# A causal mask moved from VectorE to TensorE, and a layer normalization rewritten with statistics instructions

## The chip, the cores and the metric

The kernel runs on one core of one Trainium2 chip. The metric is the device time of one launch in microseconds (us); what is given is the median of the runs, with the lowest and the highest beside it. One more execution was profiled; all durations below come from that one.

## What is computed

A batch of 4 sequences of 1536 tokens (1024 made from patches, 512 of text), each of 64 numbers, goes through two blocks with a residual sum around each: an attention with relative positions over 4 heads, and a feed-forward block that looks up keys and values in product-key tables and then runs a causal attention over 8 heads. Cut to what the change touches:

```python
def _layernorm(x, axis=-1, eps=1e-05):
    m = jnp.mean(x, axis=axis, keepdims=True)
    v = jnp.var(x, axis=axis, keepdims=True)
    return (x - m) / jnp.sqrt(v + eps)

def _L0_ffn_ref(x, ...):                       # 8 heads of 64
    q = (x @ Wq).reshape(b, n, HEADS, DIM) * DIM ** (-0.5)
    kv_scores, indices = _pk(x, Wq_pk, pk_keys)            # top 16 of 4096 per head
    k = jnp.einsum('bnhk,bnhkd->bnhd', kv_scores, keys_table[ind])
    v = jnp.einsum('bnhk,bnhkd->bnhd', kv_scores, values_table[ind])
    sim = jnp.einsum('bihd,bjhd->bhij', q, k)
    sim = jnp.where(causal, sim, neg)
    attn = jax.nn.softmax(sim, axis=-1)
    ...

h = h + _L0_attn_ref(_layernorm(h, axis=-1), ...)
h = h + _L0_ffn_ref(_layernorm(h, axis=-1), ...)
```

The second `_layernorm` and the `jnp.where(causal, ...)` are what the change computes in another way.

## The kernel before

**Tiles and rows.** The 1536 tokens of a batch are 12 tiles of 128 tokens, so there are 48 tiles in all. After an opening the program walks over 48 rows, one a tile. A row r has 12 units: four `rel` units (the heads of the first attention for tile r+2) and eight `pk` units (the heads of the causal attention for tile r-1). Between them lie single steps for other tiles: `ln` (sums of the first attention's heads and the second normalization, tile r+2), `sim`, `top`, `next`, `cand`, `second`, `pick`, `weigh` (the key lookup), `hot`, `build`, `apply` (two of the eight heads' table sums done as products), `band` and `mix` (the other six heads' sums over rows that GpSimd gathers), `rot`, `store`.

**The order** is written out by hand in `row` and made into a pipeline by `pipelined`; every engine walks the same list of steps and takes its own part of each. In front of unit n's transposes ("turn") stands the fill of unit n+1. For the pk heads the steps just in front of a fill are: head 0: `store`, `hot`; head 1: `rot`, `band`, `second`; head 2: `second`, `soft`, `lows`, `hot`; head 3: `band`, `ln`, `hot`; head 4: `pick`, `hot`; head 5: `band`, `pick`, `hot`; head 6: `sim`, `pick`; head 7: `band`, `pick`, `weigh`.

**A pk unit.** TensorE (`fill_pk`) writes the scores of one head into one to three PSUM banks of 512 columns: first the tile's own block, which ends at the diagonal (128 to 512 columns, by the tile's place), then the earlier blocks. Each block raises `scores_ready`. VectorE (`greatest`) waits for the first block, adds the matrix `future` (0 up to the diagonal, a huge negative number beyond) to its last 128 columns (line 1077), drains, takes each block's row maximum (line 1083) and joins them (line 1087). ScalarE takes the exponential (line 843) and later copies what TensorE transposes (line 630); TensorE multiplies with the values (line 646).

**The `ln` step** on VectorE is `after_attention`: it joins the heads, adds bias and residual into `h1`, and calls `layer_norm`, which is also used 12 tiles at a time in the opening. For one tile this is 21 instructions, each with a drain behind it: sum, mean, difference, square, sum, variance, the bit trick for a first guess of the reciprocal root, three Newton steps of four instructions, and the product. Then `x2_ready` lets TensorE transpose the result.

**Gathers.** GpSimd issues 96 indirect DMAs a tile (line 506) in six groups of 16 into a ring of two buffers. It waits for `rows_free`, which ScalarE raises when it has copied a `mix` result (line 895); TensorE's `mix` (line 767) waits for a group to land.

fp32 products are two passes of the array with a weight load each, so a matmul of the program stands as two records in the trace; a transpose is one.

Of the kernel before, what the change touches and what calls it, by code (L numbers as in the profile page):

```python
# [11 lines left out]
ALU = mybir.AluOpType  # L12
# [37 lines left out]
def shape_constants():  # L50

    div = np.exp(np.arange(0, D, 2, dtype=np.float32) * np.float32(-np.log(10000.0) / D)).astype(np.float64)
    pos = np.arange(S, dtype=np.float64)
    ang = div[:, None] * pos[None, :]
    pe = np.concatenate([np.sin(ang), np.cos(ang)], 0).astype(np.float32)

    lo = div[:, None] * (S - 1 - pos)[None, :]
    up = div[:, None] * (-(pos + 2))[None, :]
    root = np.sqrt(float(D))
    rot = np.stack([np.concatenate([f, g], 0) / root for a in (lo, up)  # L60
                    for f, g in ((np.cos(a), np.cos(a)), (-np.sin(a), np.sin(a)))], 1).astype(np.float32)
    rot = np.ascontiguousarray(rot.reshape(D, 4, NT, P).transpose(2, 0, 1, 3))
    i, j = np.arange(P)[:, None], np.arange(P + 1)[None, :]
    upper = (j[:, :P] >= i + 2).astype(np.int32)
    seam = (j == i + 1).astype(np.int32)
    future = np.where(j[:, :P] > i, np.float32(LOWEST), np.float32(0)).astype(np.float32)

    own = np.zeros((P, 3, H1), np.float32)
    for h in range(H1):
        own[D + h * DH1:D + (h + 1) * DH1, :, h] = 1.0 / root  # L70
    offs = np.tile(np.repeat(np.where(np.arange(H2) < NG, np.arange(H2), 0).astype(np.float32) * NKV, TOPK), (P, 1))
    t = np.arange(P)[:, None]
    dense = np.concatenate([t // 32 == np.arange(4), t // TOPK == np.arange(8), t % 32 == np.arange(32),
                            t % TOPK == np.arange(TOPK), t // TOPK % 4 == np.arange(4), np.tile(np.arange(P), (P, 1))],
                           1).astype(np.float32)
    p, f = np.arange(PATCH)[None, :], np.arange(FREQ)[:, None]
    t = 2 * np.pi * f * p / PATCH
    dft = (np.concatenate([np.cos(t), -np.sin(t)], 0) / np.sqrt(float(PATCH))).astype(np.float32)
    return {"c_pe": pe, "c_rot": rot, "c_upper": upper, "c_seam": seam, "c_future": future,
            "c_own": own.reshape(P, 3 * H1), "c_offs": offs, "c_dft": dft,  # L80
            "c_ident": np.eye(P, dtype=np.float32),
            "c_head": np.repeat(np.eye(H2, dtype=np.float32), TOPK, 0), "c_dense": dense}
# [146 lines left out]
def program(nc, a, out):  # L229
# [10 lines left out]
    with ExitStack() as ctx:  # L240
        def sb(name, shape, dt=F32):
            return ctx.enter_context(nc.sbuf_tensor(name, shape, dt))
# [62 lines left out]
        ln_q = kT[:, 1, 0:768].rearrange("p (t d) -> p t d", t=NT)  # L305
        xTs = kT[0:D, 2, 0:S]
        embT = kT[0:D, 3, 0:NTOK * P]
        stat = sb("stat", [P, 6, NT])
        tl_n = sb("tl_n", [P, 1, D]); tl_q = sb("tl_q", [P, 1, D])
        qq = sb("qq", [P, P + 1])  # L310
        rowmax = sb("rowmax", [P, 2]); rowpart = sb("rowpart", [P, 2, 3])
# [201 lines left out]
        def _(pe):  # L513
# [47 lines left out]
            def walk_pe(plan, b, at):  # L561
# [50 lines left out]
                def fill_pk(u):  # L612
                    _, t, h = u
                    if h == 0:
                        copied(("mixT", t, GROUPS - 1))
                    for (n, bank, last), g in zip(plan.s[u], blocks_of(u)):
                        score_bank((n, bank, last))
                        c, w = g * BANK, columns_of(u, g)
                        pe.matmul(S_ps[:, bank * BANK:bank * BANK + w], q2T[t % 2][:, h, :], kT[:, h // 2, c:c + w],  # L619
                                  start=True, stop=True).then_inc(scores_ready, 1)  # L620

                def turn(u):

# [347 lines left out]
        def _(dve):  # L971
# [66 lines left out]
            def walk_dve(plan, b, at):  # L1038
# [19 lines left out]
                def greatest(u):  # L1058
# [5 lines left out]
                    if kind == "rel":  # L1064
                        over = t % 4 == 3 and t + 1 < NT
                        dve.wait_ge(scores_ready, at("s", uses[2 if over else 1][0] + 1))
                        stand(dve)
                        dve.copy_predicated(S_ps[:, t * P:(t + 1) * P], upper[:], X_ps[:, 0:P])
                        dve.drain()
                        w = P + 1 if t + 1 < NT else P  # L1070
                        dve.copy_predicated(S_ps[:, t * P:t * P + w], seam[:, 0:w], X_ps[:, P:P + w])
                        dve.drain()
                        uses = uses[1:]
                    else:
                        dve.wait_ge(scores_ready, at("s", uses[0][0] + 1))
                        c = uses[0][1] * BANK + t % 4 * P
                        dve.tensor_tensor(S_ps[:, c:c + P], S_ps[:, c:c + P], future[:], ALU.add)
                        dve.drain()
                    for n, (use, g) in enumerate(zip(uses, blocks)):
                        if n:  # L1080
                            dve.wait_ge(scores_ready, at("s", use[0] + 1))
# [8 lines left out]
                def heads_sum(o, sums, inv, n, dst):  # L1090
# [7 lines left out]
                    dve.tensor_reduce(dst, o[:].rearrange("p h d -> p d h"), AX.X, ALU.add)  # L1098
                    dve.drain()

                def after_attention(t):
                    copied(("wout", t))
                    heads_sum(relo, sum1[:], inv1, H1, tl_q[:, 0, :])
# [2 lines left out]
                    dve.wait_ge(h0_in[t % 2], b * (NT // 2) * 16 + 16 * (t // 2) + 16)  # L1106
                    dve.tensor_tensor(h1[t % 4][:], tl_q[:, 0, :], h0[t % 2][:], ALU.add).then_inc(h0_used, 1)
                    dve.drain()
                    layer_norm(h1[t % 4][:].unsqueeze(1), tl_n[:], tl_q[:], 1)
                    dve.drain().then_inc(x2_ready, 1)  # L1110

                def fill_band(t, g):
# [214 lines left out]
```

## Time and profile before

| | |
|---|---|
| median of 3 runs | 6799.88 us (6798.77 to 6802.04) |
| the profiled execution | 6781.14 us, its span 6779.5 us |
| TensorE matmuls | busy 5154.3 us, 76% of the span |
| VectorE | busy 4728.5 us, 70% |
| ScalarE | busy 2788.4 us, 41% |
| GpSimd | busy 4401.0 us, 65% |
| mean granted TensorE clock | 0.844 |
| chain that ended last | PE 36%, DVE 18%, POOL 17%, issue 12%, ACT 9%, DVEq 7% |

No engine is busy throughout. The chain of the whole span goes through several engines, so what an instruction is worth has to be read where it stands: from the order of time around it, and from which engine waits for which there. Between GpSimd's busy records lies the time in which it issues a DMA, so its busy share is less than the share in which it can take nothing else.

### The profile page before, as it was taken

Reading aid. Unit: us, or ns where it says so; the run is one execution under the profiler, and the core shown is the slowest. Engines: PE = TensorE matmul, PEld = TensorE weight load, DVE = VectorE, ACT = ScalarE, POOL = GpSimd, SP = SyncE. Lnnn points to the kernel's source line nnn. Section 1 sums busy time; section 2 is a strip of 40 time slices with the busy share of each in tenths; the row PEclk is TensorE's granted clock in tenths of the full one; section 3 lists DMA queues with packets and bytes.
Section 4 is the critical chain, followed back from the end, with each engine's and each line's share of the span. In section 5 each row is a group of like instructions: output and inputs, shape, how many; then the busy total and the mean of one; then the engine's idle time right before and its main releaser. Section 6 shows DMA issues by size and latency. Waiting matters only on the chain.

```text
span 6779.5 us, 148857 instructions
## 1 busy us (share of the span) xinstructions
PE 5154.3 (76%) x45800; PEld 3943.1 (58%) x45800; DVE 4728.5 (70%) x17629; ACT 2788.4 (41%) x8051; POOL 4401.0 (65%) x4629
## 2 busy tenths in 40 slices
PE   4557777887787777788888777787888777788777
PEld 1235656666665665666666566565666565566565
DVE  1357777777776777777677677777777677777762
ACT  0023344444444434444444344444444444344434
POOL 0007777776666677767666677776666677777774
PEclk8668888888898878888898878888889888788878
DMA  5202323223222232222222223222322222222221
GB/s 108 47 24 90 93 80 93 91 77 93 73 85 74 87 93 78 93 88 76 78 86 71 85 82 99 82 91 76 90 75 85 73 91 91 80 90 90 75 90 46
DMA packets 298017, 553.92 MB, mean 82 GB/s; under 512 B 115572, under 2 KB 119668, under 8 KB 296692
## 3 DMA queue, kind: packets, MB, share of 16 engines
q0 software_dynamic: 149024, 308.58, 15.9%
q1 hardware_dynamic: 148214, 235.64, 11.0%
q8 instruction: 405, 6.64, 0.4%
q14 instruction: 374, 3.06, 0.1%
HBM read 535.73 MB, written 8.13 MB: 80 GB/s over the span
## 4 chain that ended last, share of the span: by engine, by line
PE 36%; DVE 18%; POOL 17%; issue 12%; ACT 9%; DVEq 7%; DMA 1%; SPq 0%; ACTq 0%; POOLq 0%
POOL union L506 17%; PE ps L749 7%; PE ps L619 6%; PE ps L646 5%; ACT union L843 5%; PE ps L609 4%; PE ps L630 3%; DVEq L1086 2%; PE ps L767 2%; PE ps L735 2%; PE ps L533 2%; DVE rowpart L1083 2%; DVE union L1254 1%; DVE scratch_v L1198 1%; DVE picked L1200 1%
## 5 line engine op out<-in xcount | busy, mean ns | idle before, releaser
L506 POOL DMA_INDIRECT union<-in_kv,index x4608 | 4387.3, 952 | 1991.2 <-issue 1624.1
L851 ACT ACTIVATE union<-ps 128x512 f32<-128x512 f32 (+3 forms) x1344 | 678.6, 551 | 1410.8 <-PE ps L630 1407.0
L843 ACT ACTIVATE union<-ps,rowmax 128x512 f32<-128x512 f32 (+3 forms) x1344 | 849.1, 645 | 764.9 <-DVE rowmax L1087 459.6
L735 PE MATMUL ps<-union 64*128 64x128 f32 x6144 | 544.8, 326 | 700.7 <-DVE union L1257 344.8
L735 PEld LDWEIGHTS ps<-union 64*128 64x128 f32 x6144 | 470.1, 225 | 770.4 <-issue 768.0
L619 PE MATMUL ps<-kT,q2T 128*128 128x512 f32 (+3 forms) x1536 | 791.2, 647 | 140.8 <-DVE scratch_v L1048 117.0
L646 PE MATMUL ps<-union,v 128*64 128x128 f32 (+1 forms) x9600 | 670.4, 324 | 218.8 <-ACT vT L907 186.7
L630 PEld LDWEIGHTS ps<-ident,union 128*128 128x128 f32 x4800 | 605.7, 150 | 328.3 <-issue 322.6
L1083 DVE TENSOR_REDUCE rowpart<-ps 128x1 f32<-128x512 f32 (+3 forms) x1216 | 731.4, 643 | 74.0 <-PE ps L619 32.0
L749 PE MATMUL ps<-spread,union 128*128 128x128 f32 x6144 | 758.0, 288 | 0.8 <-issue 0.5
L749 PEld LDWEIGHTS ps<-spread,union 128*128 128x128 f32 x6144 | 751.6, 205 | 4.8 <-issue 4.4
L646 PEld LDWEIGHTS ps<-union,v 128*64 128x64 f32 (+1 forms) x9600 | 484.4, 137 | 339.6 <-ACT vT L907 207.1
L630 PE MATMUL ps<-ident,union 128*128 128x128 f32 x4800 | 668.5, 286 | 13.3 <-ACT vT L907 3.6
L609 PE MATMUL ps<-kfeat,union 128*128 128x512 f32 (+3 forms) x1440 | 588.4, 556 | 0.0
L619 PEld LDWEIGHTS ps<-kT,q2T 128*128 128x128 f32 x1536 | 307.7, 232 | 374.8 <-issue 188.0
L767 PE MATMUL ps<-union,band 128*32 128x128 f32 x9216 | 373.0, 312 | 188.5 <-DMA union<-in_kv,index 121.2
L881 ACT ACTIVATE spread<-ps 128x512 f32<-128x512 f32 x768 | 415.2, 597 | 181.4 <-PE ps L735 181.2
L767 PEld LDWEIGHTS ps<-union,band 128*32 128x32 f32 x9216 | 282.5, 124 | 230.7 <-issue 212.2
L1048 DVE TENSOR_TENSOR scratch_v<-ps,rot 64x1024 f32<-64x1024 f32 x96 | 112.7, 1211 | 388.9 <-PE ps L665 388.9
L609 PEld LDWEIGHTS ps<-kfeat,union 128*128 128x128 f32 x1440 | 279.6, 218 | 174.5 <-issue 147.1
L1200 DVE TENSOR_REDUCE picked<-scratch_v 128x32 f32<-128x1600 f32 x192 | 349.4, 1820 | 15.3 <-issue 0.4
L1198 DVE TENSOR_TENSOR scratch_v<-scratch_v,ps 128x1600 f32<-128x1600 f32 x192 | 349.7, 1821 | 14.6 <-issue 0.4
(175 smaller groups left out, 6854.6 us busy)
## 6 DMA issues: line engine op xcount, KB each, us to landing
union<-in_kvd SPq DMA_DIRECT2D x768, 256.0 KB
union<-in_kv,index POOLq DMA_INDIRECT x4608
union<-in_x SPq DMA_DIRECT2D x4, 2048.0 KB, 13.2
union<-in_x SPq DMA_DIRECT2D x4, 1920.0 KB, 21.9
rot<-in_c_rot SPq DMA_DIRECT2D x48, 128.0 KB, 2.6
xt<-xT_scratch SPq DMA_DIRECT2D x48, 32.2 KB
h_scratch<-kT POOLq DMA_DIRECT2D x4, 384.0 KB, 12.8
xT_scratch<-kT POOLq DMA_DIRECT2D x4, 384.0 KB, 3.5
```

The lines of the kernel that those rows point to most:

```text
L506: pool.indirect_dma_start(rows[n % RING][:, s, :], None, a["kv"], bass.IndirectOffsetOnAxis(index[t % 2][:, at:at + 1], 0),).then_inc(gath ...
L609: last = pe.matmul(S_ps[:, c:e], qfeat[:, q:q + P], kfeat[:, c:e], start=True, stop=True)
L619: pe.matmul(S_ps[:, bank * BANK:bank * BANK + w], q2T[t % 2][:, h, :], kT[:, h // 2, c:c + w], start=True, stop=True).then_inc(scores_read ...
L630: last = pe.transpose(bank[:, c:c + P], probs[i][:, g * BANK + c:g * BANK + c + P], ident[:])
L646: last = pe.matmul(bank[o:o + (DH1 if kind == "rel" else DH2), 0:P], val, probsT[:, j * P:(j + 1) * P], start=(m < ways), stop=(m + ways > ...
L735: last = pe.matmul(banks[i][:, g * P:(g + 1) * P], low[r, g, :], high[r, g].rearrange("p a c -> p (a c)"), start=True, stop=True)
L749: last = pe.matmul(bank[:, 0:P], table[:, c, :], spread[:, c, :], start=(c == 0), stop=(c == CHUNKS - 1))
L767: last = pe.matmul(bank[width * i:width * (i + 1), 0:P], wide[:, own_at:own_at + width], rows[n % RING][:, s, :], start=(k == 0), stop=(k ...
L843: act.activation(probs[i][:, g * BANK:g * BANK + w], S_ps[:, bank * BANK:bank * BANK + w], ACT.Exp, bias=rowmax[:, i:i + 1], accum_out=tot ...
L851: act.activation(probsT[:, g * BANK:g * BANK + w], bank[:, 0:w], ACT.Copy).then_inc(turned_kept, 1)
L1083: ins = dve.tensor_reduce(rowmax[:, i:i + 1] if len(blocks) == 1 else rowpart[:, i, n:n + 1], S_ps[:, c:c + columns_of(u, g)], AX.X, ALU.m ...
L1198: dve.tensor_tensor(m4, m4, cand_i[:, hs, :].unsqueeze(2).broadcast_to([P, 2, TOPK, NCAND]), ALU.mult)
```

## The change

Three edits, two of which belong together:

- The scores' mask. `fill_pk` splits the tile's own block: the last 128 columns are written by a product that leaves the sum open, then a product of the identity with `future` is added to the same columns, then, where the block is wider than 128 columns, one more product writes the columns left of them. `scores_ready` is raised once, by the last of them. `greatest` loses its addition and drain and keeps the wait. The masked constant becomes -1e30.
- The normalization in `after_attention` calls the new `norm_rows`: mean and variance by `bn_stats` and `bn_aggr`, then variance plus eps, the bit trick, three Newton steps of two fused instructions, and one instruction that subtracts the mean and multiplies by the root. That is 13 instructions. `layer_norm` stays for the opening's batches.
- A tile `moments` of 8 columns is added.

```diff
-    future = np.where(j[:, :P] > i, np.float32(LOWEST), np.float32(0)).astype(np.float32)
+    future = np.where(j[:, :P] > i, np.float32(-1.0e30), np.float32(0)).astype(np.float32)
...
                         c, w = g * BANK, columns_of(u, g)
-                        pe.matmul(S_ps[:, bank * BANK:bank * BANK + w], q2T[t % 2][:, h, :], kT[:, h // 2, c:c + w],
-                                  start=True, stop=True).then_inc(scores_ready, 1)
+                        at_s = bank * BANK
+                        if g == t % NT // 4:
+                            w -= P
+                            pe.matmul(S_ps[:, at_s + w:at_s + w + P], q2T[t % 2][:, h, :], kT[:, h // 2, c + w:c + w + P],
+                                      start=True, stop=False)
+                            last = pe.matmul(S_ps[:, at_s + w:at_s + w + P], ident[:], future[:], start=False, stop=True)
+                        if w:
+                            last = pe.matmul(S_ps[:, at_s:at_s + w], q2T[t % 2][:, h, :], kT[:, h // 2, c:c + w],
+                                             start=True, stop=True)
+                        last.then_inc(scores_ready, 1)
...
                         dve.wait_ge(scores_ready, at("s", uses[0][0] + 1))
-                        c = uses[0][1] * BANK + t % 4 * P
-                        dve.tensor_tensor(S_ps[:, c:c + P], S_ps[:, c:c + P], future[:], ALU.add)
-                        dve.drain()
+                        stand(dve)
...
+                def norm_rows(src, dst):
+
+                    mean, var, minus, inv, tmp = moments[:, 6:7], moments[:, 7:8], stat[:, 1, 0:1], stat[:, 4, 0:1], stat[:, 5, 0:1]
+                    var_eps, half = stat[:, 2, 0:1], stat_bits[:, 3, 0:1]
+                    dve.bn_stats(moments[:, 0:6], src)
+                    dve.drain()
+                    dve.bn_aggr(moments[:, 6:8], moments[:, 0:6])
+                    dve.drain()
+                    dve.tensor_scalar(var_eps, var, EPS, None, ALU.add)
+                    dve.drain()
+                    dve.tensor_scalar(half, stat_bits[:, 2, 0:1], 1, None, ALU.logical_shift_right)
+                    dve.tensor_scalar(minus, var_eps, -0.5, None, ALU.mult)
+                    dve.drain()
+                    dve.tensor_scalar(stat_bits[:, 4, 0:1], half, -1.0, float(0x5f3759df), ALU.mult, ALU.add)
+                    dve.drain()
+                    for _ in range(3):
+                        dve.scalar_tensor_tensor(out=tmp, in0=inv, scalar=minus, in1=inv, op0=ALU.mult, op1=ALU.mult)
+                        dve.drain()
+                        dve.scalar_tensor_tensor(out=inv, in0=tmp, scalar=1.5, in1=inv, op0=ALU.add, op1=ALU.mult)
+                        dve.drain()
+                    dve.tensor_scalar(dst, src, mean, inv, ALU.subtract, ALU.mult)
+                    dve.drain()
...
-                    layer_norm(h1[t % 4][:].unsqueeze(1), tl_n[:], tl_q[:], 1)
+                    norm_rows(h1[t % 4][:], tl_n[:, 0, :])
```

VectorE around pk head 3 of a tile, from the end of `ln` over `hot` to the first row maximum. Before (`stat` holds the statistics, `union` the tables of `hot`, `ps` is PSUM; an ISA row is a wait or a semaphore):

```order
L996 TENSOR_TENSOR stat<-stat 128x1
L998 TENSOR_TENSOR stat<-stat 128x1
L1000 TENSOR_SCALAR stat<-stat 128x1
L1002 TENSOR_TENSOR stat<-stat 128x1
L1004 TENSOR_TENSOR tl_n<-tl_n,stat 128x64
L1246 ISA
L1250 TENSOR_TENSOR union<-dense,ps 128x128
L1252 TENSOR_TENSOR ps<-drawn_w,dense 128x16
L1254 TENSOR_TENSOR union<-dense,ps 128x512
L1257 TENSOR_TENSOR union<-union,ps 128x512
L1075 ISA
L1077 TENSOR_TENSOR ps<-ps,future 128x128
```

The row maximum (line 1083) follows. The same place after, with the maximum as its last row (its line is now 1089):

```order
L1123 SCALAR_TENSOR_TENSOR stat<-stat 128x1
L1125 SCALAR_TENSOR_TENSOR stat<-stat 128x1
L1127 TENSOR_SCALAR tl_n<-h,moments,stat 128x64
L1275 ISA
L1279 TENSOR_TENSOR union<-dense,ps 128x128
L1281 TENSOR_TENSOR ps<-drawn_w,dense 128x16
L1283 TENSOR_TENSOR union<-dense,ps 128x512
L1286 TENSOR_TENSOR union<-union,ps 128x512
L1083 ISA
L1089 TENSOR_REDUCE rowpart<-ps 128x1
```

A Newton step is two rows where it was four, and the addition of `future` is gone from between `hot` and the maximum.

TensorE at one pk fill of a tile whose own block has 256 columns and which has two more blocks, with the transposes behind it. Before:

```order
L566 ISA
L619 MATMUL ps<-kT,q2T 128x256
L566 ISA
L619 MATMUL ps<-kT,q2T 128x512
L566 ISA
L619 MATMUL ps<-kT,q2T 128x512
L576 ISA
L627 ISA
L630 MATMUL ps<-ident,union 128x128 x4
```

After:

```order
L566 ISA
L622 MATMUL ps<-kT,q2T 128x128
L624 MATMUL ps<-future,ident 128x128
L626 MATMUL ps<-kT,q2T 128x128
L566 ISA
L626 MATMUL ps<-kT,q2T 128x512
L566 ISA
L626 MATMUL ps<-kT,q2T 128x512
L576 ISA
L635 ISA
L638 MATMUL ps<-ident,union 128x128 x4
```

One product of 256 columns has become three of 128, of which the middle one is the mask.

## Rows read from the trace of the kernel before

**Rows 1.** Costliest groups: line, engine, operation, count, busy us, mean ns, idle before.

```profile
L506 POOL DMA_INDIRECT union<-in_kv,index x4608 | 4387.3, 952 | 1991.2 <-issue 1624.1
```

**Rows 2.** Waits of GpSimd, whole span: who, for whom, us, times, longest.

```profile
POOL union L506 <- ACTq L896: 364.7, 97, 17.2
```

**Rows 3.** The same view, 2353 to 2846 us.

```profile
POOL union L506 <- issue: 124.4, 382, 4.9
```

**Rows 4.** Waits of TensorE's mix for gathers: whole span, then 5830 to 6500 us.

```profile
PE ps L767 <- DMA union<-in_kv,index: 121.2, 37, 16.9
PE ps L767 <- DMA union<-in_kv,index: 5.0, 2, 3.4
```

**Rows 5.** Busy time by stretch: PE, PEld, DVE, ACT, POOL (instructions), clock, DMA.

```profile
1150.00:2190.00 1040.00, 836.34 (x7694) 648.99 (x7694) 766.07 (x2796) 473.93 (x1372) 710.73 (x748) 0.88 0.28 84
2700.00:3900.00 1200.00, 955.70 (x8685) 742.52 (x8683) 871.48 (x3215) 534.00 (x1553) 812.02 (x854) 0.86 0.27 82
4300.00:5480.00 1180.00, 937.92 (x8610) 729.75 (x8610) 871.57 (x3241) 529.61 (x1544) 809.50 (x850) 0.87 0.28 83
5830.00:6500.00 670.00, 529.80 (x4896) 412.67 (x4896) 504.40 (x1968) 294.66 (x861) 485.44 (x511) 0.85 0.27 84
```

**Rows 6.** Order of time on VectorE, 3265.8 to 3291.8 us: start, us, instruction.

```profile
3266.14 0.22 DVE L978 TENSOR_REDUCE stat<-h 128x1 f32<-128x64 f32 x1
3266.43 0.15 DVE L980 TENSOR_SCALAR stat<-stat 128x1 f32<-128x1 f32 x1
...
3268.24 0.16 DVE L996 TENSOR_TENSOR stat<-stat 128x1 f32<-128x1 f32 x1
3268.48 0.16 DVE L998 TENSOR_TENSOR stat<-stat 128x1 f32<-128x1 f32 x1
...
3271.04 0.23 DVE L1004 TENSOR_TENSOR tl_n<-tl_n,stat 128x64 f32<-128x64 f32 x1
...
3272.68 0.69 DVE L1257 TENSOR_TENSOR union<-union,ps 128x512 f32<-128x512 f32 x1
3273.28 0.29 DVE L1077 TENSOR_TENSOR ps<-ps,future 128x128 f32<-128x128 f32 x1
3273.65 1.49 DVE L1083 TENSOR_REDUCE rowpart<-ps 128x1 f32<-128x128 f32 x3
...
3279.08 1.82 DVE L1200 TENSOR_REDUCE picked<-scratch_v 128x32 f32<-128x1600 f32 x1
3281.17 0.29 DVE L1250 TENSOR_TENSOR union<-dense,ps 128x128 f32<-128x128 f32 x1 [0.27 <-issue]
```

**Rows 7.** Order of time on TensorE, 3241 to 3320 us, idle time before in brackets.

```profile
3243.63 4.21 PE L619 MATMUL ps<-kT,q2T 128*128 128x128 f32 x6 [2.67 <-DVE scratch_v L1048]
...
3249.31 7.31 PE L749 MATMUL ps<-spread,union 128*128 128x128 f32 x64
...
3257.90 2.21 PE L619 MATMUL ps<-kT,q2T 128*128 128x128 f32 x6
...
3265.07 1.30 PE L646 MATMUL ps<-union,v 128*64 128x128 f32 x18
...
3273.70 2.08 PE L735 MATMUL ps<-union 64*128 64x128 f32 x16 [4.09 <-DVE union L1257]
3278.00 2.39 PE L646 MATMUL ps<-union,v 128*64 128x128 f32 x18 [2.22 <-ACT vT L907]
3280.32 3.60 PE L619 MATMUL ps<-kT,q2T 128*128 128x128 f32 x6
...
3304.41 4.21 PE L619 MATMUL ps<-kT,q2T 128*128 128x128 f32 x6 [0.45 <-ACT sim L940]
```

**Rows 8.** Groups by form, whole span: count, busy us, mean ns, idle before.

```profile
L619 PEld LDWEIGHTS ps<-kT,q2T 128*128 128x128 f32 x1536 | 307.7, 232 | 374.8 <-issue 188.0 <-DVE scratch_v L1048 127.7 <-ACT sim L940 31.9
L1077 DVE TENSOR_TENSOR ps<-ps,future 128x128 f32<-128x128 f32 x384 | 112.6, 293 | 301.6 <-PE ps L619 301.5
```

**Rows 9.** Waits, whole span: VectorE's mask for the scores.

```profile
DVE ps L1077 <- PE ps L619: 301.5, 132, 10.5
```

More of the change, by code:

```diff
@@ L307, in program @@
         embT = kT[0:D, 3, 0:NTOK * P]
-        stat = sb("stat", [P, 6, NT])
+        stat = sb("stat", [P, 6, NT]); moments = sb("moments", [P, 8])
         tl_n = sb("tl_n", [P, 1, D]); tl_q = sb("tl_q", [P, 1, D])
```

## The prediction

> **What bounds the kernel now.** I first asked whether GpSimd's gathers leave anything to win. A gather is busy 952 ns [rows 1], and where nothing holds GpSimd up, 382 issues add 124.4 us of idle time, 0.33 us each [rows 3]. So 96 gathers, one tile, need at least 96 x 1.28 = 123 us, and 48 tiles 5900 us of the span. Apart from that GpSimd waits 364.7 us for a free buffer [rows 2]. This is all that a faster TensorE or VectorE can give back in the 48 rows, and only where those engines set the pace.
>
> The waits of TensorE's mix for gathers tell where that is. They come to 121.2 us in the whole span; asked stretch by stretch, there are none from 1150 to 2190, from 2700 to 3900 and from 4300 to 5480 us, and 5.0 us from 5830 to 6500 us [rows 4]. In between, TensorE catches up with the gathers, which is when the causal attention is short (few blocks of scores), and a shorter step there only makes it wait longer. The four stretches last 4090 us together and hold 748 + 854 + 850 + 511 = 2963 gathers [rows 5], or 2963 / 96 = 31 rows. **A microsecond saved on the path of a row is worth about 31 us**, and nothing in the other 17 rows.
>
> Then the order of time in such a row. TensorE waits 4.09 us for the last instruction of `hot` (line 1257) [rows 7], and `hot` stands right behind `ln` on VectorE [rows 6]. From there VectorE hardly pauses: mask, maxima, three instructions of `pick`, the next `hot` [rows 6]. So from `ln` through heads 3, 4 and 5 VectorE is the bound. Before and behind it is TensorE: the fill of head 1 is followed by the 7.31 us of `apply`, the fill of head 2 comes without a pause behind that, and the fill behind `sim` (head 6) starts as soon as ScalarE frees the banks [rows 7]. VectorE's wait for scores ahead of the mask shows the same: 132 of 384 times [rows 9], which is nearly three heads of eight.
>
> **The normalization.** Before: from the start of line 978 at 3266.14 to the end of line 1004 at 3271.04 + 0.23, that is 5.13 us for 21 dependent instructions. A narrow one with its drain takes 0.235 us from start to start (3268.24 to 3268.48), one over 64 columns 0.29 (3266.14 to 3266.43) [rows 6]. After: 13 instructions. Twelve at 0.235 are 2.82; `bn_stats` reads the 64 columns as line 978 does, 0.29; sum 3.1 us. **Saved: 2.0 us a row.** No row shows `bn_stats`, `bn_aggr` or a fused instruction on one column with a scalar from memory. If `bn_stats` went over its input twice (0.6) and each of the six fused ones cost 0.05 more, 1.4 would be saved; if the shift and the multiplication, which have no drain between them, overlap, 2.2. I take 2.0. It lies on the path: TensorE's 4.09 us of idle time shrink to about 2, so `hot` is still what it waits for.
>
> **The mask on VectorE.** It takes 293 ns [rows 8], and with its drain 0.37 us from its start to that of the maximum (3273.28 to 3273.65) [rows 6]. Removing it is worth this where VectorE sets the pace: heads 3, 4 and 5, and head 0, whose maximum releases the exponentials that stand ahead of ScalarE's copies. For heads 1, 2, 6 and 7 the scores come later than VectorE does, or `apply` covers everything. I count three of the four: in head 4 the fill before ran at half speed, 3.60 us [rows 7], and there TensorE's last block, not the mask, can hold the last maximum. **Saved: 3 x 0.37 = 1.1 us a row**; 0.7 to 1.5. The semaphore instruction put in the mask's place I cost at nothing, since the wait stood there before.
>
> **The mask on TensorE.** Each of the 384 fills gets a product of 128 columns more; the split of the own block adds no columns. `apply` shows the price of such products with a new weight matrix each: 64 passes in 7.31 us, 0.114 us a pass, two passes a product, 0.23 us [rows 7]. At the lower level of the clock the same fill takes 4.21 us against 2.21 [rows 7], so up to 0.43. It is on the path where TensorE sets the pace: heads 1, 2, 6 and 7, at 0.25 each, since heads 1 and 6 run partly at the lower level. **Added: 4 x 0.25 = 1.0 us a row**; 0.9 to 1.7. For heads 0, 3, 4 and 5 TensorE's idle time hides it; were that gone, it would cost 0.9 more. Behind the fill on TensorE stand the transposes of the head before, and VectorE's wait for the longer own block. ScalarE, SP and GpSimd get no instruction and lose none.
>
> **The sum.** 2.0 + 1.1 - 1.0 = 2.1 us a row; times 31 rows, 65 us. The profiled execution took 6781.14 us around a span of 6779.5 us, so it would take 6716 us. The median is 18.7 us above it, and I take the 65 us off the median: 6799.88 - 65 = **6735 us**. Between the ends it is from 1.4 + 0.7 - 1.7 = 0.4 us (12 us in all) to 2.2 + 1.5 - 0.9 = 2.8 us a row (87 us): 6788 to 6713 us.
>
> **Rivals.**
>
> *Weight loads come into the open (slower).* The split turns one product into three where the own block is wider than 128 columns (three tiles of four), and into two where it isn't; that is 3.5 more weight loads a fill on average, and a load of line 619 is busy 232 ns [rows 8]. If none of them hid behind a pass, a fill would take 3.5 x 0.232 + 0.23 = 1.0 us more, in four heads 4.2 us a row against 3.1 saved, so +1.1 x 31 = +34 us: 6834 us. It decides from 0.78 us a fill on (3.1 / 4). Against it: `apply` loads other weights for every pass and still goes at 0.114 us a pass [rows 7], and the loads are the same shape. The Trainium skill speaks on both sides in "TensorE: Matmul & The Clock Gate": by its section on weight-path perf modes the fast load does not apply to FP32, and by "Step-by-step: what each phase is for" the queue pulls the next load ahead of the matmul that is running; by the first alone the sum would be 6834 us, by the second it stays 6735 us, and the row of `apply` agrees with the second. Chance 0.06.
>
> *The gathers take over sooner.* With faster rows TensorE falls behind later and catches up earlier, so fewer rows count, say 20 for 31: 42 us, 6758 us. For it: 17 rows are bound that way already. Against: the 364.7 us of waits [rows 2] are five times what is saved. Chance 0.15.
>
> *The clock pays as well.* After the pause of 4.09 us `build` (line 735), the products with the values and the next fill ran slowly: 2.39 us against 1.30 for line 646, 3.60 against 2.21 for line 619 [rows 7], 2.5 us more. If a pause of 2 us leaves the clock up, heads 3 and 4 lose that, but VectorE sets the pace there, so that perhaps 1 us of it reaches the path: 3.1 x 31 = 96 us, 6704 us. Chance 0.13.
>
> *The statistics instructions are dear.* If `bn_stats` and `bn_aggr` took 1 us each, as no row of this width does, the normalization would save 0.5 and the row 0.6 at best; with TensorE's share at 1.5, 0.1. That is 0 to 19 us: around 6792 us. Chance 0.08.
>
> **Chances.** Forecast 0.58, gathers sooner 0.15, clock 0.13, dear statistics 0.08, weight loads 0.06. What a measurement of this kernel can tell from no change is about 0.2%, 13.6 us. Faster: 0.58 + 0.15 + 0.13 = 0.86; within: 0.08; slower: 0.06. The range leaves out the last case and half of the fourth, and some of the low end of the clock's: 6692 to 6780 us.
>
> **What would show it.** VectorE's `ln` from `bn_stats` to the last instruction in about 3.1 us; no instruction between `hot` and the maximum; TensorE's wait for `hot` behind head 3 down from 4.09 to about 2 us; a pk fill of three blocks in 2.4 us where it was 2.21; GpSimd's waits for buffers down from 364.7 to about 300 us; the mix's waits for gathers not below 121.2 us. The prediction is wrong if the pk fills grow by 0.8 us and more, if TensorE's idle time in front of `build` stays at 4 us, or if the mix waits for gathers in stretches where it did not.

## The result, and the profile after

The changed kernel took 6698.92 us (median of 4 runs, 6685.04 to 6719.89) beside 6800.92 us of the kernel before on the same chip (6798.77 to 6802.04). The ratio is 0.9864, its 95% interval 0.9846 to 0.9883: a gain of 80 to 105 us, where 65 was forecast. The profiled execution took 6697.02 us around a span of 6695.3 us; the mean granted clock is 0.856 (0.844 before).

The page of the kernel after: span, busy time by engine, the engines' shares of the chain that ended last, and the group of the gathers.

```profile
span 6695.3 us, 150345 instructions
...
PE 5193.1 (78%) x47144; PEld 4062.7 (61%) x47144; DVE 4565.1 (68%) x16861; ACT 2782.8 (42%) x8051; POOL 4402.7 (66%) x4629
...
PE 39%; POOL 17%; DVE 16%; issue 12%; ACT 9%; DVEq 5%; DMA 1%; SPq 0%; ACTq 0%; POOLq 0%
...
L506 POOL DMA_INDIRECT union<-in_kv,index x4608 | 4388.9, 952 | 1906.3 <-issue 1629.2
```

VectorE is busy 163 us less than before (4728.5), TensorE 39 us more (5154.3), and both stand like that on the chain: TensorE 39% for 36%, VectorE 16% for 18%. A gather costs what it did [rows 1]; GpSimd's idle time fell by 85 us.

Order of time on VectorE of the kernel after, from `ln` to the first row maximum of head 3 (start us, duration us, instruction; idle time before in brackets), which answers to [rows 6]:

```profile
3220.34 0.23 DVE L1111 BATCH_NORM_STATS2 moments<-h 128x6 f32<-128x64 f32 x1
...
3223.29 0.46 DVE L1127 TENSOR_SCALAR tl_n<-h,moments,stat 128x64 f32<-128x64 f32 x1
...
3225.16 0.69 DVE L1286 TENSOR_TENSOR union<-union,ps 128x512 f32<-128x512 f32 x1
3225.76 1.48 DVE L1089 TENSOR_REDUCE rowpart<-ps 128x1 f32<-128x128 f32 x3
```

`ln` lasts 3.41 us in this row (3220.34 to 3223.75), and the maximum follows `hot` with no instruction between. Over the 48 tiles the median of `ln` is 3.33 us, where it was 5.19: 1.87 us less.

Order of time on TensorE of the kernel after around the same place, which answers to [rows 7] (line 619 has become lines 622, 624 and 626; 735 is 743; 646 is 654):

```profile
3197.07 0.80 PE L622 MATMUL ps<-kT,q2T 128*128 128x128 f32 x2 [2.67 <-DVE scratch_v L1056]
...
3198.09 3.62 PE L626 MATMUL ps<-kT,q2T 128*128 128x512 f32 x4
...
3211.86 0.49 PE L622 MATMUL ps<-kT,q2T 128*128 128x128 f32 x2
3212.18 0.39 PE L624 MATMUL ps<-future,ident 128*128 128x128 f32 x2
3212.40 1.88 PE L626 MATMUL ps<-kT,q2T 128*128 128x512 f32 x4
...
3216.10 1.16 PE L743 MATMUL ps<-union 64*128 64x128 f32 x16
...
3226.26 1.45 PE L743 MATMUL ps<-union 64*128 64x128 f32 x16 [2.16 <-DVE union L1286]
3230.11 2.39 PE L654 MATMUL ps<-union,v 128*64 128x128 f32 x18 [2.39 <-ACT vT L915]
3232.43 0.80 PE L622 MATMUL ps<-kT,q2T 128*128 128x128 f32 x2
...
3233.44 2.07 PE L626 MATMUL ps<-kT,q2T 128*128 128x512 f32 x4
...
3252.98 0.49 PE L622 MATMUL ps<-kT,q2T 128*128 128x128 f32 x2 [0.45 <-ACT sim L948]
3253.31 0.39 PE L624 MATMUL ps<-future,ident 128*128 128x128 f32 x2
3253.53 1.88 PE L626 MATMUL ps<-kT,q2T 128*128 128x512 f32 x4
```

A fill of three blocks goes from 3211.86 to 3214.28: 2.42 us, where it took 2.21. At the lower level of the clock it takes 4.64 us (3197.07 to 3201.71) for 4.21. The pause in front of `build` is 2.16 us here for 4.09 (over the whole span 220.6 / 69 = 3.2 us on average, for 344.8 / 81 = 4.3), and the 16 products behind it take 1.45 us for 2.08 (1.16 without a pause, at 3216.10). The fill behind `sim` (head 6) now finds the clock up and takes 2.43 us, where it took 4.21.

Waits of the kernel after, whole span (who, for whom: us, times, longest), which answer to [rows 2, 4]:

```profile
POOL union L506 <- ACTq L904: 275.0, 81, 16.7
PE ps L743 <- DVE union L1286: 220.6, 69, 6.2
PE ps L775 <- DMA union<-in_kv,index: 189.9, 48, 16.7
```

GpSimd's waits for a free buffer fell from 364.7 to 275.0 us, by 90 us, which is about the gain itself: the last gather is issued 85 us sooner (6714.5 us before, 6629.5 after), and the two profiled executions are 84 us apart. TensorE's mix waits 69 us longer for the gathers.

### The profile page after: what moved, and what is told of

The parts are those of the page before. It is cut to its first block, busy times and chain, and to the rows that moved or that the text cites. A ratio compares the mean times of both kernels' runs of the same rounds, so it can differ in the third digit from the quotient of the medians.

```text
span 6695.3 us, 150345 instructions
## 1 busy us (share of the span) xinstructions
PE 5193.1 (78%) x47144; PEld 4062.7 (61%) x47144; DVE 4565.1 (68%) x16861; ACT 2782.8 (42%) x8051; POOL 4402.7 (66%) x4629
## 4 chain that ended last, share of the span: by engine, by line
PE 39%; POOL 17%; DVE 16%; issue 12%; ACT 9%; DVEq 5%; DMA 1%; SPq 0%; ACTq 0%; POOLq 0%
POOL union L506 17%; PE ps L757 8%; PE ps L654 5%; PE ps L626 5%; ACT union L851 5%; PE ps L609 4%; PE ps L638 3%; PE ps L775 2%; DVE rowpart L1089 2%; DVEq L1092 2%; PE ps L743 2%; PE ps L533 2%; PE ps L622 2%; ACT union L859 2%; DVE union L1283 1%
## 5 line engine op out<-in xcount | busy, mean ns | idle before, releaser
L743 PE MATMUL ps<-union 64*128 64x128 f32 x6144 | 509.5, 310 | 525.8 <-DVE union L1286 220.6
L654 PE MATMUL ps<-union,v 128*64 128x128 f32 (+1 forms) x9600 | 662.5, 322 | 220.6 <-ACT vT L915 188.5
L743 PEld LDWEIGHTS ps<-union 64*128 64x128 f32 x6144 | 437.9, 211 | 595.5 <-issue 592.5
L626 PE MATMUL ps<-kT,q2T 128*128 128x512 f32 (+3 forms) x1344 | 615.5, 586 | 2.7 <-ACT union L851 2.7
L775 PE MATMUL ps<-union,band 128*32 128x128 f32 x9216 | 366.9, 308 | 240.0 <-DMA union<-in_kv,index 189.9
L1222 DVE TENSOR_TENSOR scratch_v<-ps,fin_pos 128x1600 f32<-128x1600 f32 x192 | 348.8, 1817 | 0.7 <-issue 0.2
```

Source lines behind the costliest of these rows:

```text
L626: last = pe.matmul(S_ps[:, at_s:at_s + w], q2T[t % 2][:, h, :], kT[:, h // 2, c:c + w], start=True, stop=True)
L654: last = pe.matmul(bank[o:o + (DH1 if kind == "rel" else DH2), 0:P], val, probsT[:, j * P:(j + 1) * P], start=(m < ways), stop=(m + ways > ...
L743: last = pe.matmul(banks[i][:, g * P:(g + 1) * P], low[r, g, :], high[r, g].rearrange("p a c -> p (a c)"), start=True, stop=True)
L775: last = pe.matmul(bank[width * i:width * (i + 1), 0:P], wide[:, own_at:own_at + width], rows[n % RING][:, s, :], start=(k == 0), stop=(k ...
```

## Experiments

Ratios are to the kernel before, run on the same chip beside each; the interval behind them is the 95% interval. One thousandth is 6.8 us. The kernels with narrow instructions in `ln`, and the last two, ran on another chip than the other experiments; between chips only the ratios are compared.

### The normalization alone, the mask alone

The new normalization in the kernel before:

```diff
-                    layer_norm(h1[t % 4][:].unsqueeze(1), tl_n[:], tl_q[:], 1)
+                    norm_rows(h1[t % 4][:], tl_n[:, 0, :])
```

> The kernel before with the new normalization alone; the mask stays on VectorE. Theory (the prediction's sum): 2.0 us in each of 31 rows, 62 us off 6801, so 6739 us (6720 to 6757). Rival (the mask carries the gain): above 6770 us. Rival (the clock pays as well, through the shorter pause of TensorE behind ln): below 6715 us.

Measured: 6716.84 us beside 6803.99, ratio 0.9875 (0.9860 to 0.9891), 74 to 95 us. This is nearly the whole gain, and more than the 62 us of the sum: the expected range was missed by 3 us, and the bound of the clock's rival by 2. Of the changed kernel with that line undone, so that only the mask is moved:

> The kernel before with the mask on TensorE alone; the old normalization stays. Theory: 1.1 us saved on VectorE and 1.0 added on TensorE in each of 31 rows, so about 6798 us (6780 to 6815). Rival (the mask carries what the prediction missed, some 40 us): 6750 to 6770 us. Rival (weight loads come into the open): above 6820 us.

Measured: 6805.78 us, ratio 1.0001 (0.9993 to 1.0010). The move of the mask alone is worth nothing that can be told, as its terms in the sum said (1.1 saved, 1.0 added). The waits of these two kernels, first the normalization alone, then the mask alone:

```profile
POOL union L506 <- ACTq L896: 296.5, 76, 15.1
PE ps L735 <- DVE union L1280: 253.6, 75, 6.2
```

```profile
POOL union L506 <- ACTq L904: 376.8, 94, 16.1
PE ps L743 <- DVE union L1286: 324.0, 77, 7.3
```

Only the normalization shortens GpSimd's waits (364.7 before). TensorE's wait for `hot` (344.8 us in 81 times before) falls by 91 us with the normalization and by 21 with the mask.

The mean granted clock of the kernel with the mask alone is 0.846 to 0.850 in its runs, that of the kernel before beside it 0.839 to 0.843. So the price of the mask's product, as it stands in the time, holds what the clock gave back; no run separates the two.

### The mask on TensorE in four heads only

A net of nothing can be two terms that cancel or two terms of nothing. In this kernel TensorE adds the mask only where the prediction saw VectorE set the pace, and VectorE keeps it in heads 1, 2, 6 and 7:

```diff
-                        if g == t % NT // 4:
+                        if g == t % NT // 4 and h in (0, 3, 4, 5):
...
-                        stand(dve)
+                        if h in (0, 3, 4, 5):
+                            stand(dve)
+                        else:
+                            c = uses[0][1] * BANK + t % 4 * P
+                            dve.tensor_tensor(S_ps[:, c:c + P], S_ps[:, c:c + P], future[:], ALU.add)
+                            dve.drain()
```

> The changed kernel, with the mask on TensorE for heads 0, 3, 4 and 5 alone, where VectorE sets the pace; heads 1, 2, 6 and 7 get it on VectorE again. Theory: the 1.0 us a row that TensorE pays in those four heads comes back, in 22 to 31 rows 22 to 31 us off 6699, so 6668 to 6677 us. Rival (VectorE's mask is on the path in those heads too, or TensorE's is hidden): 6695 to 6715 us.

Measured: 6684.79 us (6678.93 to 6693.19), ratio 0.9828 (0.9815 to 0.9840). It is the fastest of the kernels that make all gathers, ahead of the kernel before and of the changed one; its interval does not touch the latter's. The time lies between the two that were expected, above 6677 and below 6695 us, and the ratios decide: against the changed kernel it gains 0.9864 - 0.9828 = 24 us (9 to 40 by the two intervals; 4 products x 0.25 x 31 rows = 31 in the sum, 22 with the 22 rows that the expectation allowed); against the normalization alone 0.9875 - 0.9828 = 32 us (18 to 46; 3 x 0.37 x 31 = 34 in the sum). Both terms of the mask exist, the sizes that were forecast lie in the intervals, and in the changed kernel the two nearly cancel. The group of the mask in this kernel, and GpSimd's wait:

```profile
L1088 DVE TENSOR_TENSOR ps<-ps,future 128x128 f32<-128x128 f32 x192 | 56.5, 294 | 277.6 <-PE ps L626 275.6 <-issue 1.2
```

```profile
POOL union L506 <- ACTq L904: 247.3, 80, 15.5
```

The 192 masks left on VectorE have 275.6 us of waiting for TensorE's scores in front of them, nearly all of the 301.5 us that the 384 had [rows 8]. These are the heads in which VectorE has time for the mask.

### The price of the split and of the product

The own block written by one product, and the mask added to its last 128 columns:

```diff
+                        own = g == t % NT // 4
+                        last = pe.matmul(S_ps[:, at_s:at_s + w], q2T[t % 2][:, h, :], kT[:, h // 2, c:c + w],
+                                         start=True, stop=not own)
+                        if own:
+                            last = pe.matmul(S_ps[:, at_s + w - P:at_s + w], ident[:], future[:], start=False, stop=True)
```

> The changed kernel, but the tile's own block is written by one product of its full width and the mask added to its last 128 columns by a second: two products where there were three, as many columns. Theory (columns are what counts, weight loads hide behind passes): as the changed kernel, 6685 to 6712 us. Rival (weight loads are in the open): two loads of 0.23 us less in four heads of three tiles in four, 1.4 us a row, some 30 to 40 us less: 6660 to 6670 us.

Measured: 6699.76 us, ratio 0.9852 (0.9839 to 0.9865), which is the changed kernel's within what can be told, and not the 30 to 40 us less of the rival. The weight loads that the split adds are hidden, all or most of them.

The mask's product made twice, the first time with the sum left open (the mask is then added twice):

```diff
+                            pe.matmul(S_ps[:, at_s + w:at_s + w + P], ident[:], future[:], start=False, stop=False)
                             last = pe.matmul(S_ps[:, at_s + w:at_s + w + P], ident[:], future[:], start=False, stop=True)
```

> The changed kernel with the mask product made twice in each pk fill (twice -1e30 masks as well). Theory (0.23 to 0.25 us of TensorE in the four heads where it sets the pace, hidden in the other four, in 25 to 31 rows): 23 to 31 us over 6700, so 6723 to 6731 us. Rival (the added product is hidden everywhere): 6695 to 6705 us. Rival (each product and its weight loads are in the open in all eight heads): 45 us and more over, from 6745 us on.

Measured: 6711.07 us beside 6795.36, ratio 0.9872 (0.9856 to 0.9889). The groups by form, of both products:

```profile
L624 PE MATMUL ps<-future,ident 128*128 128x128 f32 x768 | 184.2, 330 | 0.0
L625 PE MATMUL ps<-future,ident 128*128 128x128 f32 x768 | 182.0, 326 | 0.0
```

The second product is as busy as the first, yet the ratio grew by 0.0008 only, 5 us, where 24 to 32 us over the changed kernel were expected; the two intervals together leave room for 0 to 22 us. From the start of one fill to that of the next, head 2 grew by 0.22 us in most tiles, as expected; head 3 did not grow in most; heads 1, 6 and 7, where it was expected as well, scatter by 1 us and more both ways. So more than half of the expected price is missing in the time. One rival is the clock: the mean granted clock is 0.863 to 0.868 in the runs of this kernel and 0.856 to 0.861 in those of the changed one, so the second product may be paid for by the clock that it keeps up. Whether it is was not settled. The product's price rests on the kernel with four heads, which took it away (0.854 to 0.856).

### Half of the gathers

How many rows count is a question of the gathers. In both kernels every second gather is left out, and TensorE waits for half as many; half of the looked-up values are then old ones, and GpSimd has time to spare.

```diff
-                        for s in range(GROUP):
+                        for s in range(0, GROUP, 2):
```

> The kernel before with half of the gathers: every second one of a group of 16 is left out, so GpSimd needs about 61 us a tile and cannot set the pace. Every other instruction stays. It is the base for the next run. Theory (gathers bind 17 rows of 48, by some 10 us each): 6801 - 170 = 6630 us, 6560 to 6680. Rival (gathers never bind): 6790 to 6810 us.

> The changed kernel with half of the gathers, as before_half. Theory (what was gained in 31 rows is now gained in all 48): the difference to before_half is 102 x 48 / 31 = 158 us, 130 to 175. Rival (gathers had nothing to do with where the gain is made): the same 102 us, 85 to 115.

Measured: 6689.55 us for the kernel before with half of the gathers (ratio 0.9847, 0.9831 to 0.9863), 6547.52 us for the changed one (0.9634, 0.9617 to 0.9650), beside 6795.36. GpSimd's waits for a free buffer, first before, then after, both with half of the gathers:

```profile
POOL union L506 <- ACTq L896: 3193.9, 264, 30.0
```

```profile
POOL union L506 <- ACTq L904: 3055.4, 261, 31.6
```

In neither does the mix wait for a gather. The first expectation was a miss: in the kernel before the gathers cost 6795.36 - 6689.55 = 106 us, not 170. The difference of the two kernels is 142 us, in the expected range (158 was its value), against 92 to 102 with all gathers: 40 to 50 us of the gain are lost to them. Spread over 48 rows it is 142 / 48 = 2.96 us a row, more than the 2.1 of the sum. It is not spread evenly, though: the part on why the prediction was right has the rows.

### The clock, and the length of the normalization

Eight products of 128 columns into a bank that `build` overwrites, in TensorE's pause before `build` in head 3, in the kernel before. They leave VectorE's instructions as they were. The edit also takes the wait for the two banks ahead of the wait for `hot`, in every `build`; both still stand ahead of its products. Cut to the products:

```diff
+                    if (e, k) == (1, 1):
+                        stand(pe)
+                        for _ in range(8):
+                            pe.matmul(banks[0][:, 0:P], ident[:], future[:], start=True, stop=True)
                     pe.wait_ge(hot_ready, b * (NT * ND * PARTS) + (t * ND + e) * PARTS + k + 1)
```

> The kernel before with eight products of 128 columns (1.8 us at the higher level of the clock, 3.4 at the lower) that nobody reads, put on TensorE into its 4 us pause in front of build, behind head 3 of the tile. VectorE is as before. Theory that the clock pays as well (a shorter pause keeps it up, which gives 20 us of the gain): 6770 to 6790 us. Rival (the clock changes nothing on the path there): 6798 to 6812 us. Rival (the products run into the wait and delay build): above 6812 us.

Measured: 6779.95 us beside 6795.36, ratio 0.9981 (0.9968 to 0.9993). Work without any use makes the kernel 5 to 22 us faster, as expected. Then the normalization alone, made longer by narrow instructions ahead of its last one, 4 or 8 of them:

```diff
+                    for _ in range(8):
+                        dve.tensor_scalar(stat[:, 0, 0:1], mean, 0.5, None, ALU.mult)
+                        dve.drain()
                     dve.tensor_scalar(dst, src, mean, inv, ALU.subtract, ALU.mult)
```

> The new normalization alone, with four narrow VectorE instructions and their drains put into it that nobody needs, 4 x 0.235 = 0.94 us: half of what it saves. Theory (31 rows, one microsecond there is 31 us): 6717 + 29 = 6746 us, 6738 to 6754. Rival (the clock pays as well, so the time is steeper than its share of VectorE): 6717 + 43 = 6760 us and more.

> The same with eight such instructions, 1.88 us, which is all that the new normalization saves. Theory that the gain is VectorE's time in ln and nothing else: back at the kernel before, 6790 to 6808 us. Rival (31 us a microsecond, the rest comes from something other than that time): 6717 + 58 = 6775 us.

Measured beside 6787.78: 6741.99 us with 4 (ratio 0.9933, 0.9918 to 0.9948; median of `ln` 4.16 us) and 6774.22 us with 8 (0.9981, 0.9968 to 0.9993; 5.12 us). The plain times meet the theory with 4 and the rival with 8, but the kernel before takes 16 us less on this chip; as ratios of 6801 they are 6755 and 6788 us, a mere 1 and 2 us outside the theory's ranges. `build` of five kernels in their costliest groups (busy us, mean ns; idle time before, and for what): before, the normalization alone, that with 8 instructions more, before with products in the pause, and the changed kernel.

```profile
L735 PE MATMUL ps<-union 64*128 64x128 f32 x6144 | 544.8, 326 | 700.7 <-DVE union L1257 344.8
```

```profile
L735 PE MATMUL ps<-union 64*128 64x128 f32 x6144 | 525.2, 317 | 600.1 <-DVE union L1280 253.6
```

```profile
L735 PE MATMUL ps<-union 64*128 64x128 f32 x6144 | 542.7, 325 | 694.8 <-DVE union L1283 337.6
```

```profile
L739 PE MATMUL ps<-union 64*128 64x128 f32 x6144 | 526.2, 317 | 580.9 <-DVE union L1261 213.4
```

```profile
L743 PE MATMUL ps<-union 64*128 64x128 f32 x6144 | 509.5, 310 | 525.8 <-DVE union L1286 220.6
```

The same 6144 records are shorter wherever the pause before them is shorter, and as long as before where 8 narrow instructions bring the pause back. So how long `build` takes goes with the pauses in front of it, whether a faster VectorE or useless products shorten them.

The three lengths of `ln` give the price of its time. From 3.29 us (normalization alone) to 5.12 us the ratio goes from 0.9875 to 0.9981: 72 us for 1.83 us, 39 us for each. Between the two padded kernels, which ran on one chip, it is 0.9981 - 0.9933 = 33 us for 0.96 us, 34 us for each. But with `ln` at 5.12 us, 0.07 us below its old length and thus worth 3 us, the kernel is still 13 us faster than before (5 to 22). This rests on one chip and a small difference; the two profiled executions are 7 us apart. What the 13 us are is open: the pause and the clock are back to where they were (326 and 325 ns above), and the two kernels differ else only in the instructions that `ln` is made of and in the tile `moments`.

Last, four such products in the pause of the changed kernel and of the one with the mask in four heads:

> The changed kernel with four products of 128 columns (0.9 to 1.7 us) that nobody reads in TensorE's pause in front of build behind head 3, which is now 3.2 us long on average. In the kernel before eight of them gave 15 us. Theory (the shorter pause has already kept the clock up, so little is left): 6690 to 6703 us. Rival (the products help as much as before): 6680 to 6688 us. Rival (they delay build): above 6710 us.

> The mask on TensorE for heads 0, 3, 4 and 5 alone, with the same four products in the pause. Theory: as mask_four, 6678 to 6690 us, or a few us less. Rival (the products help as in the kernel before): 6665 to 6675 us.

Measured: 6702.83 us (ratio 0.9877, 0.9859 to 0.9895) and 6695.06 us (0.9869, 0.9849 to 0.9889). In the first they bring nothing, in the second the ratio is worse by 0.9869 - 0.9828 = 28 us, although the mean clock of the profiled execution rose from 0.855 to 0.862 there; both expectations for it were missed. The kernel with four heads itself was not run on this second chip, and the plain times are 10 us apart, so a loss is likely and its size is not shown. With pauses of 3.2 us on average the products no longer help; that they make the waiting `build` late is argued, not shown.

## Why the prediction was right, and where its numbers were off

The direction and the range were right: 6698.92 us lies in the range, 36 us below the value. But it also lies 14 us below the best end of the sum (6713 us), and the value of the clock's rival, 6704 us, is nearer than the forecast's; the range reached that far only because part of that rival was put into it. The normalization carries the gain and the mask's two terms nearly cancel, as forecast. The normalization's term is too small, and its working, one price for each of 31 rows, did not hold.

**The length of `ln`** was forecast at 3.1 us and is 3.33; the saving is 1.87 us, not 2.0. The groups of its instructions, by form:

```profile
L1111 DVE BATCH_NORM_STATS2 moments<-h 128x6 f32<-128x64 f32 x48 | 10.9, 228 | 4.3
L1113 DVE BATCH_NORM_AGGREGATE moments<-moments 128x2 f32<-128x6 f32 x48 | 8.7, 182 | 3.5
L1123 DVE SCALAR_TENSOR_TENSOR stat<-stat 128x1 f32<-128x1 f32 x144 | 31.7, 220 | 14.0 <-issue 2.2
L1125 DVE SCALAR_TENSOR_TENSOR stat<-stat 128x1 f32<-128x1 f32 x144 | 23.3, 162 | 11.8 <-issue 1.4
L1127 DVE TENSOR_SCALAR tl_n<-h,moments,stat 128x64 f32<-128x64 f32 x48 | 16.4, 341 | 3.8
```

The statistics instructions cost what a sum over 64 columns and a narrow instruction cost; the rival of dear statistics falls. The fused ones with a scalar from memory take 220 ns for 162 with a constant, so three of the six cost the extra that the pessimistic bound gave to all. The last one, with two scalars from memory over 64 columns, was counted as narrow and takes 341 ns on average.

**The number of rows, 31, at one price each, is the step that failed.** The stretches asked were shorter than the ones without waits for gathers. Busy time by stretch in the kernel before (columns as in [rows 5]), over the widest stretches in which the mix waits for no gather:

```profile
1105.00:2420.00 1315.00, 1038.81 (x9589) 809.50 (x9587) 971.15 (x3612) 587.54 (x1710) 906.08 (x953) 0.86 0.28 83
2695.00:4004.00 1309.00, 1038.86 (x9450) 809.24 (x9441) 955.26 (x3519) 577.38 (x1682) 894.82 (x940) 0.86 0.27 83
4275.00:5573.00 1298.00, 1026.59 (x9435) 802.84 (x9433) 955.43 (x3521) 577.06 (x1681) 896.54 (x940) 0.86 0.28 84
5845.00:6492.00 647.00, 513.24 (x4736) 401.42 (x4738) 487.87 (x1874) 286.16 (x837) 467.99 (x492) 0.86 0.28 85
```

That is 3325 gathers, 34.6 rows. **The opening was left out**: three `ln` stand ahead of the first gather, whose start moved. Gathers of the kernel before, then after (least, median and longest ns; first and last start in us):

```profile
L506 POOL DMA_INDIRECT union<-in_kv,index x4608: 938/944/1977, 504.6 to 6714.5; - x192
```

```profile
L506 POOL DMA_INDIRECT union<-in_kv,index x4608: 938/944/1938, 497.3 to 6629.5; - x192
```

The first gather starts 7.3 us sooner, of which three `ln` make 3 x 1.87 = 5.6 (9.7 with the normalization alone, and at 504.0 us again with 8 narrow instructions). By this count the normalization is worth 34.6 x 1.87 + 7 = 72 us, not 62, and 72 is what the narrow instructions took back.

That sum meets the total and not the rows in which the time was gained. Busy time by stretch (columns as in [rows 5]) from the first product of `mix` of tile 5 to that of tile 10, and from there to tile 14 (tiles counted from 0); the kernel before, the normalization alone, the changed kernel:

```profile
1146.00:1803.00 657.00, 525.06 (x4823) 408.10 (x4823) 490.63 (x1839) 295.87 (x862) 462.68 (x488) 0.86 0.28 85
1803.00:2349.00 546.00, 428.77 (x4007) 333.74 (x3997) 396.96 (x1469) 246.74 (x716) 358.52 (x377) 0.88 0.26 79
```

```profile
1136.00:1784.00 648.00, 524.03 (x4811) 406.73 (x4807) 484.94 (x1799) 295.27 (x862) 465.91 (x489) 0.87 0.31 86
1784.00:2330.00 546.00, 438.00 (x4014) 338.42 (x4010) 391.39 (x1437) 247.61 (x717) 356.67 (x376) 0.87 0.28 79
```

```profile
1140.00:1777.00 637.00, 522.79 (x4951) 413.35 (x4948) 473.08 (x1759) 295.01 (x861) 467.24 (x491) 0.89 0.31 88
1777.00:2325.00 548.00, 444.19 (x4120) 352.34 (x4120) 383.62 (x1405) 247.04 (x716) 356.38 (x375) 0.88 0.28 79
```

All these tiles lie in the stretches counted above. Five tiles gained 20 us in the changed kernel, and the four behind them, in which VectorE is busy 13 us less, gained nothing. The tiles 17 to 21 and 29 to 33 gained 32 and 23 us in the same way: with the first five, 15 tiles made 75 of the 78 us that lie between the first gather and the last. GpSimd's waits agree: over the gathers of the tiles 10 to 13, 22 to 25 and 34 to 37 they are 213 us of the 364.7 before, and 218 us in the changed kernel. With half of the gathers in both kernels the same 12 tiles gained 7 of the 133 us between the first gather and the last, so it is not the gathers that hold them. In 12 of the 34.6 rows the saving was worth nothing on balance, and 5 us a row came in 15 others, where the sum had 2.1. That 34.6 rows at one price meet the total is in part luck. The granted clock differs with the rows, from 0.86 to 0.89 where the time was gained and 0.88 in both kernels where none was. With the normalization alone, whose products are those of the kernel before, TensorE is busy 9 us longer in the four tiles that gained nothing. Why they gain nothing is open.

**The mask's two terms** (34 saved, 31 added) were about right; 32 (18 to 46) and 24 us (9 to 40) is what the four heads show. That heads 1, 2, 6 and 7 belong to TensorE and 0, 3, 4 and 5 to VectorE holds for the two groups; no head was tested by itself.

**Weight loads in the open** were to show as 1.0 us a fill. The fill grew by 0.21 us, and the kernel without the split takes the same time. On the two rules of the Trainium skill's page "TensorE: Matmul & The Clock Gate" that the prediction weighed, the trace agrees with the second here, "Step-by-step: what each phase is for", by which loads are pulled ahead of the running product.

**The gathers take over sooner** was wrong. The stretches without such waits in the kernel after:

```profile
1108.00:2393.00 1285.00, 1047.44 (x9819) 832.47 (x9808) 929.88 (x3415) 581.60 (x1695) 899.29 (x945) 0.88 0.30 85
2655.00:3940.00 1285.00, 1045.43 (x9857) 832.01 (x9855) 936.09 (x3450) 586.59 (x1710) 902.77 (x950) 0.88 0.30 85
4216.00:5374.00 1158.00, 945.08 (x8857) 750.07 (x8857) 834.62 (x3023) 529.41 (x1539) 803.34 (x845) 0.89 0.30 84
5772.00:6404.00 632.00, 516.83 (x4848) 411.31 (x4848) 469.44 (x1782) 285.74 (x836) 466.74 (x489) 0.87 0.30 87
```

They hold 3229 gathers, 33.6 rows, where that rival had 20. The granted clock in them is 0.87 to 0.89, where it was 0.86. But gathers do take some of the gain: with half of them the two kernels are 40 to 50 us farther apart.

**The clock pays as well** happened, by how much is open. Behind the pause of 2.16 us `build` lost 0.6 us of its 2.08, and the next fill took 3.08 us (3232.43 to 3235.51) for 3.60 although it holds the mask's product, but the products with the values (line 654) still took 2.39: some 1.2 us in this row, where the rival saw 2.5. Products in the pause of the kernel before bring 13 us at the unchanged length of `ln`. With half of the gathers the 142 us are, at one price for all rows, 1.87 x 48 + 7 = 97 us of the normalization and 45 us else, 0.9 us a row, near the 1.0 that this rival gave; the mask's net and the open 13 us may be among them. But the part of the clock in the changed kernel was not measured by itself: the lengths of `ln` price its time together with what the clock does as the pause changes. For a share of the clock speaks that the rows gained 5 us where `ln` and the mask's terms come to 2; against it, that the 13 us which stayed have a clock as slow as before.

Of what the prediction said would show it: nothing stands between `hot` and the maximum, the fill takes 2.42 us for the forecast 2.4, the pause 2.16 for about 2 (3.2 on average), GpSimd's waits are 275.0 for about 300, and the mix waits 189.9 us for gathers, not below 121.2.

## What to carry to other kernels

Move a small step between engines only in those places where its new engine waits and its old one is waited for: the mask moved everywhere was worth nothing, moved in four heads of eight 32 us. Count the rows in which a saving can be on the path from the waits themselves, to the edges of each stretch, and look for the same step in the opening. Then read behind the change in which rows the time was gained: a total that fits does not show that each row paid the same. A chain of narrow dependent instructions is paid by count (0.235 us each here), so one that does two of its steps is worth the 0.06 us more that it takes.

## What was not expected of the hardware

- `bn_stats` over 64 columns takes 228 ns, where a plain sum over them takes 220 (0.22 in [rows 6]), and `bn_aggr` 182 ns. Of the two fused instructions on one column the one with a scalar from memory takes 220 ns, the one with a constant 162; their operations differ too, so that the scalar makes the difference is not shown by itself.
- A pause of 4.09 us on TensorE left `build` behind it at 2.08 us, one of 2.16 us at 1.45, where 1.16 us stand for it without a pause. Useless products in the long pause made the kernel 13 us faster (5 to 22); in the shorter one they brought nothing or a loss.
- Splitting an fp32 product of 256, 384 or 512 columns into one of its last 128 and one of the rest, with a weight load more for each pass, cost nothing that can be told (0.9864 and 0.9852).
